# Scan loop of a Mamba mixer: drives as TensorE products of turned dtu with diagonal blocks of B, and Y summed unturned

## The chip, the cores and the metric

One core of a Trainium2 chip runs the whole program in one launch. The core has TensorE (matmul, with a weight load ahead of each), VectorE, ScalarE, GpSimd, SyncE, which here only issues DMA transfers, and 16 DMA engines. The metric is device microseconds from launch to end. The kernel before took 816.95 us, the median of 3 runs (814.16 to 817.22). Times inside the program come from one profiled execution.

## The reference, cut to what matters

The program is a chain of four residual layers: a Mamba mixer, a mixture of experts, a linear attention and the mixture of experts again. Only the mixer is touched by the change.

```
dt = softplus(dt_low @ W_dt + b_dt);  A = -exp(A_log)
dA = exp(dt[..., None] * A);  dB = dt[..., None] * Bc[:, :, None, :]
s = da_t * state + db_t * u_t           # scan over the tokens
y = einsum('blms,bls->blm', states, Cc) + x_m * D
y = y * silu(z);  out = y @ W_out
```

There are 2 batches of 2048 tokens, 256 channels and 16 states, all in float32. With dtu = dt * u, what is added to a state at token t is dtu[t, channel] * B[t, state]: this is called the drive.

## The kernel before

Tokens are worked in 4 chunks of 1024, channels in 2 blocks (k) of 128, states one by one. That makes 128 steps (step n is chunk g, block k, state s), 32 to a chunk. Channels lie on the partitions and the 1024 tokens along the free axis. Each engine has its own program in program order, written out by hand in `for n in range(STEPS)` loops; semaphores hold them together.

A step has these parts:

- ScalarE makes `decay` = exp(rate * dt), 128x1024 (`fade`, L548).
- A drive is made in PSUM, in one of two pairs of banks (`pair(n)`). Who makes it is set by the table `MAKERS`, 32 letters for the steps of a chunk. In 11 of 32 TensorE spreads B over the partitions by a matmul (`broadcast`, L895) and VectorE multiplies by dtu (`force`, L710). In 13 ScalarE, and in 4 GpSimd, multiplies the turned dtu (`dtu_T`, tokens on the partitions) by B into `drive_T` (L526, L385), and TensorE turns the eight 128x128 blocks back into PSUM by transposes (L970). In the last 4 (`lone`) GpSimd multiplies dtu by a row of B that a DMA has spread (L396).
- VectorE scans: `state` = decay * state + drive (`tensor_tensor_scan`, L734).
- GpSimd multiplies `state` by C, spread by a DMA (L415), into `product`.
- TensorE sums the products of the 16 states in PSUM. It does so three steps later (`LAG`) by eight transposes per step (`sum_state`, L946), so Y comes out turned, tokens on the partitions. ScalarE copies it out (`take_y`, L543) and TensorE turns it back (piece `back`, L875).

TensorE's program in step n is: wait until scan n-2 has ended, the drive of step n, the sum of step n-3, and then the `pieces` due in step n. Pieces are the work of the next chunk: the projections `u`, `z`, `mixed`, `v`, the turning of B and dtu (`bT`, `turn`), and `out`, the output projection of the chunk before. Lists such as `U_AT` and `V_AT` say in which step each piece stands. Two PSUM banks (`PIECE`) serve them all, so a piece waits until what was in its bank has been taken out. TensorE does its instructions strictly in this order.

A matmul whose flag `is_transpose` is set is one MATMUL instruction in the trace. An ordinary float32 matmul of the program is two: L884 has 48 matmuls in three chunks and 96 instructions, L946 has 1024 and 1024.

Of the kernel before, what the change touches and what calls it, by code (L numbers as in the profile page):

```python
# [35 lines left out]
def mamba(nc, X, ident, eps, w_tap, early, front, home, gate_w, x, W_in, conv_w, conv_b, A_log, D, W_x, W_dt, b_dt, W_out):  # L36
# [19 lines left out]
    TURNS = 3  # L56
    C_AT, B_AT = 64, 96
    SPLIT, LOW_AT, ONE_AT = 64, 64, 112
    LONES = 2
# [3 lines left out]
    with nc.cleanup_on_exit(), ExitStack() as ctx:  # L63
# [17 lines left out]
        pick_r = sb("pick_r", [P, NS, P], F32R)  # L81
# [5 lines left out]
        u = sb("u", [P, NCHUNK, KB, CHUNK])  # L87
        z = sb("z", [P, KB, CHUNK])
        dt = sb("dt", [P, KB, CHUNK])
        dtu = sb("dtu", [P, KB, CHUNK])  # L90
        b_split = sb("b_split", [P, NCHUNK, CHUNK], F32R)
        low_c = sb("low_c", [P, CHUNK])
        low = low_c[0:ONE_AT + 1]
        cb_rows = low_c[C_AT:B_AT + NS]
        carry = sb("carry", [P, KB, NS])
        decay = sb("decay", [P, RING, CHUNK])
        state = sb("state", [P, RING, CHUNK])
        product = sb("product", [P, RING, CHUNK])
# [3 lines left out]
        drive_T = sb("drive_T", [P, TURNS, CT, P])  # L102
        y_T = sb("y_T", [P, CT, P])
        b_all = sb("b_all", [P, LONES, CHUNK])
        lone_drive = sb("lone_drive", [P, LONES, CHUNK])

# [3 lines left out]
        ring = u[:, 0].rearrange("p k (t d) -> p (k t) d", d=DM)  # L110
        home["f_at"] = lambda i: ring[:, i % ring.shape[1], :]
# [4 lines left out]
        xn = decay[:].rearrange("p r (t d) -> p (r t) d", d=DM)  # L116
        pick = state[:, 0:2, :].rearrange("p a (s q) -> p (a s) q", q=P)
        w_u = product[:, 0, 0:CH]
        w_x = product[:, 2, 0:KB * (R + 2 * NS)].rearrange("p (k n) -> p k n", k=KB)
        stats = product[:, 3, 0:BATCH * TILES * 6].rearrange("p (i n) -> p i n", n=6)  # L120
        taps = product[:, 1, 0:KC * CH].rearrange("p (j c) -> p j c", j=KC)
        cb_dram = nc.dram_tensor("cb_dram", [NCHUNK, B_AT + NS - C_AT, CHUNK], F32, kind="Internal").ap()
# [25 lines left out]
        b_high = sem("b_high")  # L148
        b_ready = sem("b_ready")
# [6 lines left out]
        b_bcast = sem("b_bcast")  # L156
# [4 lines left out]
        act_drive = sem("act_drive")  # L161
        pool_drive = sem("pool_drive")
        drive_turned = sem("drive_turned")
        b_loaded = [sem(f"b_loaded{r}") for r in range(LONES)]
        lone_driven = sem("lone_driven")
        lone_decayed = sem("lone_decayed")
        c_loaded = [sem(f"c_loaded{r}") for r in range(RING)]
        decay_ready = sem("decay_ready")
        drive_ready = sem("drive_ready")
# [4 lines left out]
        y_taken = sem("y_taken")  # L174
        y_back = sem("y_back")
# [13 lines left out]
        TAKE_Y = 5  # L189
        ACT_LATER = {"u": 2, "z": 3, "mixed": 2, "v": 3, "bT": 1, "turn": 2, "f": 3}  # L190
        DVE_LATER = {"mixed": 1, "v": 3, "back": 1, "out": 1}
# [5 lines left out]
        EARLY = 3  # L197
        EAGER = 2
        SKIPS = (11, 14)

        def maker(n):
            return BY[MAKERS[n // NS % KB][n % NS]]

        def made(n, *by):

            return sum(maker(i) in by for i in range(n))

        V_AT, BACK_AT, OUT_AT, TURN_AT = ((26, 0), (23, 7), (9, 13), (31, 6))
        U_AT = ((2, 2, 4, 5), (9, 10, 10, 12), (14, 15, 16, 17), (17, 20, 21, 22))
        F_AT = (25, 26, 27, 28)
        Z_AT, MIXED_AT, BT_AT = ((15, 18, 19, 22), (25, 25), 30)

        LONE_AT = [n for n in range(STEPS) if maker(n) == "lone"]

        def beside(g):
# [3 lines left out]
            out += [("back", g, 0, t, (BACK_AT[0],)) for t in range(TB)]  # L222
            if g:
                out += [("back", g - 1, 1, t, (BACK_AT[1],)) for t in range(TB)]
                out += [("out", g - 1, 0, t, (OUT_AT[t],)) for t in range(TB)]
# [35 lines left out]
        def count_of(kind, g, k, t):  # L261
# [3 lines left out]
            if kind in ("v", "turn", "z", "back"):  # L265
                return (g * KB + k) * TB + t + 1
# [182 lines left out]
        def _(act):  # L449
# [88 lines left out]
            def take_y(h):  # L538
                if h:
                    act.wait_ge(y_back, TB * h)  # L540
# [1557 lines left out]
```

## Time and profile before

| what | value |
|---|---|
| median of 3 runs | 816.95 us (814.16 to 817.22) |
| span of the profiled execution, first to last instruction | 811.7 us |
| first scan starts, last state sum starts | 47.23 us, 447.29 us |
| TensorE busy over the span | 613.8 us (76%) |
| GpSimd busy over the span | 605.4 us (75%) |
| VectorE, ScalarE busy over the span | 560.7 us, 506.0 us |

The span is read as a start (to about 47 us), the scan loop (47 to 448 us), a short tail of the mixer, and the other layers from about 465 us. A busy TensorE in the table counts each matmul from its start to its modelled end, and those overlap; what a matmul costs in a stream is read from the distance between starts. The profiled span lies 5.25 us below the median of the runs.

### The profile page before, as it was taken

The numbers are of one execution on the slowest core, as the hardware profiler recorded it, in microseconds if no ns is written. First come the engines' busy times: TensorE is split into PE (matmuls) and PEld (weight loads), VectorE is DVE, ScalarE is ACT, GpSimd is POOL, SyncE is SP. The second block draws the span as 40 slices with busy tenths as digits, with TensorE's granted clock in tenths as the row PEclk, the third lists the DMA queues.
The fourth block names the chain that finished last, engine by engine and source line by source line (L and its number), as shares of the span: only waits on it lengthen the run. The fifth ranks groups of instructions, "written<-read, shape, count | busy, mean of one in ns | idle before, by whom it ended". The sixth has DMA issues, their size and how long they took to land. (4 is left out here: it accounts for less than half of the span.)

```text
span 811.7 us, 11414 instructions
## 1 busy us (share of the span) xinstructions
PE 613.8 (76%) x3747; PEld 460.3 (57%) x3747; DVE 560.7 (69%) x1014; ACT 506.0 (62%) x1020; POOL 605.4 (75%) x428
## 2 busy tenths in 40 slices
PE   7859999799997999967868726999443861589842
PEld 5427667487674876756657515766333750457531
DVE  5488989899898998999989588232116569822210
ACT  2478999787987889978896485433113369122400
POOL 6069999989999899998989382778860035378875
PEclk9969999799998999989999955999785995589967
DMA  5065855647455575655552093533334004153332
GB/s 158 10 203 159 253 190 158 216 158 248 168 193 179 169 234 169 191 199 201 198 182 104 2 280 85 156 36 41 40 28 108 1 1 110 25 150 43 40 37 26
DMA packets 71131, 104.52 MB, mean 129 GB/s; under 512 B 15545, under 2 KB 49122, under 8 KB 71074
## 3 DMA queue, kind: packets, MB, share of 16 engines
q1 hardware_dynamic: 59122, 93.58, 36.4%
q0 software_dynamic: 11264, 8.66, 8.0%
q10 hardware_dynamic: 688, 1.57, 0.7%
q8 instruction: 30, 0.49, 0.2%
q14 instruction: 27, 0.22, 0.1%
HBM read 90.12 MB, written 13.63 MB: 128 GB/s over the span
## 5 line engine op out<-in xcount | busy, mean ns | idle before, releaser
L415 POOL TENSOR_TENSOR product<-state,c_all 128x1024 f32<-128x1024 f32 x128 | 301.6, 2393 | 18.3 <-DVE state L734 14.4
L946 PE MATMUL m_psum<-ident,product 128*128 128x128 f32 x1024 | 138.1, 281 | 10.7 <-DVE state L734 5.7
L946 PEld LDWEIGHTS m_psum<-ident,product 128*128 128x128 f32 x1024 | 118.5, 145 | 32.8 <-issue 14.9
L734 DVE TENSOR_TENSOR_SCAN state<-decay,carry,m_psum 128x1024 f32<-128x1024 f32 x56 | 129.5, 2336 | 6.8 <-issue 4.1
L734 DVE TENSOR_TENSOR_SCAN state<-decay,m_psum 128x1024 f32<-128x1024 f32 x56 | 125.9, 2276 | 8.7 <-PE m_psum L970 3.3
L526 ACT ACTIVATE drive_T<-dtu_T,b_T 128x128 f32<-128x128 f32 x416 | 130.0, 393 | 1.2 <-PE m_psum L970 1.1
L548 ACT ACTIVATE decay<-dt,decay_rate 128x1024 f32<-128x1024 f32 x112 | 126.6, 1142 | 5.7 <-DVE state L734 4.1
L1460 ACT ACTIVATE f_f_T<-f_psum,f_b_T 128x512 f32<-128x512 f32 x64 | 44.0, 687 | 134.8 <-PE f_psum L1719 134.8
L1401 POOL DMA_INDIRECT f_got<-f_table,f_tokens x64 | 65.4, 1021 | 56.8 <-DVE f_tokens L1570 40.7
L840 PE MATMUL m_psum<-xn_T,w_tap 128*128 128x512 f32 (+2 forms) x128 | 69.4, 656 | 16.9 <-DVE dt L679 15.2
L970 PE MATMUL m_psum<-ident,drive_T 128*128 128x128 f32 x544 | 72.6, 277 | 9.2 <-DVE state L734 8.9
L970 PEld LDWEIGHTS m_psum<-ident,drive_T 128*128 128x128 f32 x544 | 62.2, 142 | 26.5 <-DVE state L734 14.0
L1694 PE MATMUL f_psum<-f_w_T,f_f_T 128*128 128x128 f32 x512 | 63.4, 284 | 8.2 <-ACT f_f_T L1460 8.2
L1694 PEld LDWEIGHTS f_psum<-f_w_T,f_f_T 128*128 128x128 f32 x512 | 61.1, 199 | 13.3 <-issue 8.6
L1586 DVE TENSOR_SCALAR f_y_T<-f_psum,f_gamma 128x512 f32<-128x512 f32 x16 | 13.0, 810 | 72.7 <-PE f_psum L1683 72.7
L1411 POOL DMA_INDIRECT between<-f_f,f_tokens x32 | 50.2, 1570 | 16.6 <-issue 8.5
L1719 PE MATMUL f_psum<-f_y_T,f_w_T 128*128 128x512 f32 x128 | 60.0, 613 | 1.8 <-DVE f_y_T L1586 1.8
L1411 POOL DMA_INDIRECT out<-f_f,f_tokens x32 | 50.4, 1574 | 14.2 <-issue 9.1
L396 POOL TENSOR_TENSOR lone_drive<-dtu,b_all 128x1024 f32<-128x1024 f32 x16 | 38.5, 2408 | 29.7 <-DMA b_all<-cb_dram 29.7
L710 DVE TENSOR_TENSOR m_psum<-m_psum,dtu 128x1024 f32<-128x1024 f32 x44 | 53.4, 1213 | 3.4 <-PE m_psum L895 3.1
L1601 DVE TENSOR_TENSOR f_f<-f_psum,f_b_all 128x512 f32<-128x512 f32 x16 | 11.0, 690 | 55.5 <-PE f_psum L1694 55.5
L840 PEld LDWEIGHTS m_psum<-xn_T,w_tap 128*128 128x128 f32 x128 | 23.2, 208 | 32.4 <-DVE dt L679 16.4
(261 smaller groups left out, 1074.9 us busy)
## 6 DMA issues: line engine op xcount, KB each, us to landing
c_all<-cb_dram SPq DMA_DIRECT2D x128, 512.0 KB, 4.2
b_all<-cb_dram SPq DMA_DIRECT2D x16, 512.0 KB, 5.1
f_table<-f_rows SPq DMA_DIRECT2D x2, 2176.0 KB, 12.3
X<-in_L_attn_a_x SPq DMA_DIRECT2D x4, 512.0 KB, 7.3
f_w_raw<-in_L_ffn_fc2s SPq DMA_DIRECT2D x1, 2048.0 KB, 17.8
between<-f_f SPq DMA_DIRECT2D x1, 2048.0 KB, 9.4
X<-between SPq DMA_DIRECT2D x4, 512.0 KB, 6.0
out<-f_f SPq DMA_DIRECT2D x1, 2048.0 KB, 9.4
```

What stands on the lines that cost most here:

```text
L415: pool.tensor_tensor(product[:, n % RING, :], state[:, n % RING, :], c_all[:, n % RING, :], ALU.mult).then_inc(product_ready, 1)
L526: act.activation(drive_T[:, turn % TURNS, i], dtu_T[:, k, i], ACT.Copy, scale=b_T[:, g % 2, i, s:s + 1]).then_inc(act_drive, 1)
L548: act.activation(decay[:, n % RING, :], dt[:, k, :], ACT.Exp, scale=decay_rate[:, k, s:s + 1]).then_inc(decay_ready, 1)
L710: dve.tensor_tensor(pair(n), pair(n), dtu[:, k, :].rearrange("p (a t) -> p a t", t=BANK), ALU.mult).then_inc(drive_ready, 1)
L734: dve.tensor_tensor_scan(state[:, n % RING, :], flat(pair(n)) if alone else decay[:, n % RING, :], lone_drive[:, made(n, "lone") % LONES, ...
L840: ins = pe.matmul(out[:, lo:hi], w_tap[:, j, k * P:(k + 1) * P], xn_T[:, first + lo:first + hi], start=(i == 0), stop=(i == KC - 1))
L946: last = pe.matmul(psum[:, Y + i // BT, i % BT * P:(i % BT + 1) * P], product[:, n % RING, i * P:(i + 1) * P], ident[:], start=(s == 0 and ...
L970: last = pe.transpose(pair(n)[:, i // BT, i % BT * P:(i % BT + 1) * P], drive_T[:, made(n, "act", "pool") % TURNS, i], ident[:])
L1401: pool.indirect_dma_start(got[:, other, t, :], None, table, bass.IndirectOffsetOnAxis(ap=tokens[:, other, t:t + 1], axis=0)).then_inc(gath ...
L1411: pool.indirect_dma_start(dst, bass.IndirectOffsetOnAxis(ap=tokens[:, e, t:t + 1], axis=0), o[:, e % AHEAD, t, :], None, compute_op=ALU.ad ...
L1694: last = pe.matmul(psum[:, OUT + r, t * DM:(t + 1) * DM], hidden[:, r, q, t * P:(t + 1) * P], w2_T[:, e, q, :], start=(q == 0), stop=(q == ...
L1719: pe.matmul(psum[:, HID + q, :], w1_T[:, e, q * P:(q + 1) * P], y_T[:, r, :], start=True, stop=True).then_inc(hidden_summed, 1)
```

## The change

Every drive is now made by TensorE. For each chunk and state a set of eight 128x128 diagonal blocks is built in `b_diag`: block i is the identity with each row scaled by B of that token, for the 128 tokens of tile i. A drive is eight ordinary float32 matmuls (`drive`, L888): weights `dtu_T[:, k, i]`, moving operand `b_diag[:, s, i]`. One set serves both channel blocks. From the second chunk on ScalarE builds 9 of the 16 sets (eight ACTIVATE each, L491), GpSimd 4 and VectorE 3 (one TENSOR_TENSOR each, L359 and L656); in the first chunk they build 5, 6 and 5. The tables `MAKERS` and `FIRST` say who and in which step.

The sum of a step (`sum_state`, L906) is two ordinary matmuls of 512 columns with the identity as weights and the product as moving operand, so Y stays unturned; the `skip` term is two more such matmuls per half chunk instead of eight of 128 columns. `take_y`, the pieces `back` and the y_T copies go away, and VectorE gates z straight from the Y banks (`gate`). The spreading of B (`broadcast`, `force`, `pick_r`, `b_split`, `b_all`, `lone_drive`) goes away. Rings get shorter: `decay` and `product` have three buffers instead of four, dtu one instead of two, `u` three instead of four. The pieces stand in other steps, and `out` is split over two steps.

```diff
-        MAKERS = ('dddqqadpadaaadad', 'qdaaqaddaapppdaa')
-        BY = {"d": "dve", "a": "act", "p": "pool", "q": "lone"}
+        MAKERS = (("a", 19), ("d", 21), ("p", 18), ("a", 29), ("a", 22), ("a", 34), ("p", 36), ("a", 23),
...
+        OUT_AT = ((2, 2, 3, 3), (2, 2, 3, 3))
...
+            def diagonal_by_pool(g, s):
                 pool.wait_ge(bT_ready, g + 1)
+                if g:
+                    pool.wait_ge(driven, PERIOD * (g - 1) + NS + s + 1)
+                pool.tensor_tensor(b_diag[:, s], ident[:].unsqueeze(1).broadcast_to([P, CT, P]),
                                    b_T[:, g % 2, :, s:s + 1].broadcast_to([P, CT, P]),
+                                   ALU.mult).then_inc(diagonal["pool"], 1)
...
                 for i in range(first, end):
+                    act.activation(b_diag[:, s, i], ident[:], ACT.Copy,
+                                   scale=b_T[:, g % 2, i, s:s + 1]).then_inc(diagonal["act"], 1)
...
+            def gate(h):
+
+                dve.wait_ge(summed, NS * (h + 1))
+                dve.wait_ge(z_ready, h + 1)
+                dve.tensor_tensor(z[:, h % KB, :], flat(psum[:, Y:Y + TB, :]), z[:, h % KB, :],
+                                  ALU.mult).then_inc(gated, 1)
...
+            def drive(n):
+                g, k, s = place(n)
+                if k == 0:
+                    by, _ = made_at(g, s)
+                    pe.wait_ge(diagonal[by], (CT if by == "act" else 1) * made(by, g, s))
+                if s == 0 and n:
+                    pe.wait_ge(dtuT_ready, KB * g + k)
+                for i in range(CT):
+                    if n == 0 and i % BT == 0:
+                        pe.wait_ge(dtuT_first, i // BT + 1)
+                    last = pe.matmul(pair(n)[:, i // BT, i % BT * P:(i % BT + 1) * P], dtu_T[:, k, i],
+                                     b_diag[:, s, i], start=(i % BT == 0), stop=(i % BT == BT - 1),
+                                     skip_group_check=True)
+                last.then_inc(driven, 1)
...
-                for i in range(CT):
-                    last = pe.matmul(psum[:, Y + i // BT, i % BT * P:(i % BT + 1) * P],
-                                     product[:, n % RING, i * P:(i + 1) * P], ident[:],
-                                     start=(s == 0 and i % BT == 0),
-                                     stop=(s == NS - 1 and i % BT == BT - 1),
-                                     is_transpose=True, skip_group_check=True)
+                for t in range(TB):
+                    last = pe.matmul(psum[:, Y + t, :], ident[:],
+                                     product[:, n % PRODUCTS, t * BANK:(t + 1) * BANK],
+                                     start=(s == 0), stop=(s == NS - 1), skip_group_check=True)
...
-                    if n < EAGER or maker(n) == "lone":
-                        pass
-                    elif maker(n) == "dve":
-                        broadcast(n)
-                    else:
...
-                            last = pe.transpose(pair(n)[:, i // BT, i % BT * P:(i % BT + 1) * P],
-                                                drive_T[:, made(n, "act", "pool") % TURNS, i], ident[:])
-                        last.then_inc(drive_turned, 1)
+                    drive(n)
```

TensorE in the late steps of the first chunk, before. A row is a line, the operation, what it writes and reads, its shape, and how many in a row; matmuls are counted as the program has them.

```order
L970 MATMUL m_psum<-ident,drive_T 128x128 x8
L946 MATMUL m_psum<-ident,product 128x128 x8
L895 MATMUL m_psum<-b_split,pick_r 128x512 x2
L946 MATMUL m_psum<-ident,product 128x128 x8
L970 MATMUL m_psum<-ident,drive_T 128x128 x8
L941 MATMUL m_psum<-skip,u 128x128 x4
L946 MATMUL m_psum<-ident,product 128x128 x8
```

The same engine in the same part of the program with the change:

```order
L888 MATMUL m_psum<-b_diag,dtu_T 128x128 x8
L906 MATMUL m_psum<-product,ident 128x512 x2
L888 MATMUL m_psum<-b_diag,dtu_T 128x128 x8
L906 MATMUL m_psum<-product,ident 128x512 x2
L825 MATMUL m_psum<-ident,low_c 128x16 x8
L888 MATMUL m_psum<-b_diag,dtu_T 128x128 x8
L906 MATMUL m_psum<-product,ident 128x512 x2
```

Eight transposes of the drive, or two broadcasts, have become eight ordinary matmuls in every step, and the eight transposes of the sum have become two ordinary matmuls of 512 columns.

TensorE at the start of the second chunk, with the change (L835 turns dtu, L820 is the projection `v`, L843 `out`, L803 `u`):

```order
L820 MATMUL m_psum<-low_c,w_dt 128x512 x2
L888 MATMUL m_psum<-b_diag,dtu_T 128x128 x8
L906 MATMUL m_psum<-product,ident 128x512 x2
L888 MATMUL m_psum<-b_diag,dtu_T 128x128 x8
L906 MATMUL m_psum<-product,ident 128x512 x2
L843 MATMUL m_psum<-w_out,z 128x128 x8
L888 MATMUL m_psum<-b_diag,dtu_T 128x128 x8
L843 MATMUL m_psum<-w_out,z 128x128 x8
L888 MATMUL m_psum<-b_diag,dtu_T 128x128 x8
L906 MATMUL m_psum<-product,ident 128x512 x4
L803 MATMUL m_psum<-xn_T,w_tap 128x512
```

The same place before (L875 is the piece `back`, L884 `out`, L840 `u`):

```order
L840 MATMUL m_psum<-xn_T,w_tap 128x512
L895 MATMUL m_psum<-b_split,pick_r 128x512 x2
L946 MATMUL m_psum<-ident,product 128x128 x8
L870 MATMUL m_psum<-ident,dtu 128x128 x8
L970 MATMUL m_psum<-ident,drive_T 128x128 x8
L946 MATMUL m_psum<-ident,product 128x128 x8
L875 MATMUL m_psum<-ident,y_T 128x128 x8
```

`out` now stands in steps 2 and 3 of a chunk, right behind the last sum of the chunk before, where before Y was first turned back.

VectorE at its first scans, before (L710 is `force`, L734 the scan):

```order
L703 TENSOR_TENSOR dtu<-dt,u 128x1024
L710 TENSOR_TENSOR m_psum<-m_psum,dtu 128x1024
L734 SCALAR_TENSOR_TENSOR state<-decay,m_psum 128x1024
L710 TENSOR_TENSOR m_psum<-m_psum,dtu 128x1024
L734 SCALAR_TENSOR_TENSOR state<-decay,m_psum 128x1024
```

and with the change (L692 is the scan, L656 builds a set of diagonal blocks):

```order
L640 TENSOR_TENSOR dtu<-dt,u 128x512
L635 SCALAR_TENSOR_TENSOR dt<-m_psum,dt 128x512
L640 TENSOR_TENSOR dtu<-dt,u 128x512
L692 SCALAR_TENSOR_TENSOR state<-decay,m_psum 128x1024
L656 TENSOR_TENSOR b_diag<-ident,b_T 128x1024
L692 SCALAR_TENSOR_TENSOR state<-decay,m_psum 128x1024
```

The multiplications by dtu ahead of the scans are gone, and the set for the second state is built between the first scan and the second.

## Rows read from the trace of the kernel before

**Rows 1.** The page's first part: busy us, share of the span, instructions.

```profile
PE 613.8 (76%) x3747; PEld 460.3 (57%) x3747; DVE 560.7 (69%) x1014; ACT 506.0 (62%) x1020; POOL 605.4 (75%) x428
```

**Rows 2.** Loop by stretches: us, busy (count) by engine, granted clock, DMA.

```profile
core 0: us, PE busy (x) PEld busy (x) DVE busy (x) ACT busy (x) POOL busy (x), PEclk, DMA share, GB/s
45.00:145.00 100.00, 89.39 (x520) 62.85 (x520) 91.74 (x51) 91.42 (x174) 94.81 (x42) 0.91 0.60 196
145.00:245.00 100.00, 91.66 (x566) 69.24 (x566) 91.53 (x50) 85.36 (x163) 95.48 (x43) 0.93 0.57 194
245.00:345.00 100.00, 92.75 (x584) 68.63 (x583) 92.32 (x52) 89.34 (x172) 96.24 (x43) 0.97 0.59 187
345.00:447.00 102.00, 77.89 (x550) 64.50 (x549) 96.77 (x100) 86.24 (x173) 95.82 (x43) 0.95 0.50 176
```

**Rows 3.** Waits in the loop, 45 to 447 us: total us, times, longest.

```profile
POOL product L415 <- DVE state L734: 14.4, 17, 1.6
...
PE m_psum L840 <- DVE dt L679: 15.2, 3, 5.6
```

**Rows 4.** TensorE's timeline: start, us of the group, operation, count.

```profile
173.75 1.95 PE L884 MATMUL m_psum<-w_out,z 128*128 128x128 f32 x16
175.53 1.02 PE L840 MATMUL m_psum<-xn_T,w_tap 128*128 128x512 f32 x2
176.40 1.04 PE L970 MATMUL m_psum<-ident,drive_T 128*128 128x128 f32 x8
177.27 1.04 PE L946 MATMUL m_psum<-ident,product 128*128 128x128 f32 x8
178.14 1.88 PE L840 MATMUL m_psum<-xn_T,w_tap 128*128 128x511 f32 x4
179.86 1.03 PE L970 MATMUL m_psum<-ident,drive_T 128*128 128x128 f32 x8
```

**Rows 5.** TensorE's timeline in the first mixture of experts.

```profile
522.68 3.84 PE L1694 MATMUL f_psum<-f_w_T,f_f_T 128*128 128x128 f32 x32 [0.86 <-ACT f_f_T L1460]
526.35 0.60 PE L1683 MATMUL f_psum<-ident,f_got 128*128 128x128 f32 x4
```

**Rows 6.** Groups by line and form: busy us, mean ns, idle before.

```profile
L415 POOL TENSOR_TENSOR product<-state,c_all 128x1024 f32<-128x1024 f32 x128 | 301.6, 2393 | 18.3 <-DVE state L734 14.4 <-issue 3.4
...
L526 ACT ACTIVATE drive_T<-dtu_T,b_T 128x128 f32<-128x128 f32 x416 | 130.0, 393 | 1.2 <-PE m_psum L970 1.1
L734 DVE TENSOR_TENSOR_SCAN state<-decay,carry,m_psum 128x1024 f32<-128x1024 f32 x56 | 129.5, 2336 | 6.8 <-issue 4.1 <-PE m_psum L970 0.6
L548 ACT ACTIVATE decay<-dt,decay_rate 128x1024 f32<-128x1024 f32 x112 | 126.6, 1142 | 5.7 <-DVE state L734 4.1 <-DVE dt L679 1.4
...
L840 PE MATMUL m_psum<-xn_T,w_tap 128*128 128x512 f32 x104 | 56.4, 653 | 16.9 <-DVE dt L679 15.2 <-DVE xn_T L636 0.9 <-ACT xn_T L463 0.8
L710 DVE TENSOR_TENSOR m_psum<-m_psum,dtu 128x1024 f32<-128x1024 f32 x44 | 53.4, 1213 | 3.4 <-PE m_psum L895 3.1
...
L396 POOL TENSOR_TENSOR lone_drive<-dtu,b_all 128x1024 f32<-128x1024 f32 x16 | 38.5, 2408 | 29.7 <-DMA b_all<-cb_dram 29.7
...
L385 POOL TENSOR_TENSOR drive_T<-dtu_T,b_T 128x1024 f32<-128x1024 f32 x16 | 31.0, 1938 | 0.0
...
L375 POOL TENSOR_TENSOR dtu<-dt,u 128x1024 f32<-128x1024 f32 x7 | 16.9, 2418 | 0.0
```

**Rows 7.** Granted clock in two stretches around the second chunk's start.

```profile
155.00:162.00 7.00, 6.91 (x21) 4.61 (x22) 4.54 (x3) 4.08 (x7) 7.00 (x4) 0.55 0.40 152
162.00:200.00 38.00, 38.00 (x257) 29.51 (x256) 35.88 (x20) 30.48 (x68) 34.25 (x16) 1.00 0.58 197
```

**Rows 8.** Timeline: the first scan, the last state sum, and the gate behind it.

```profile
47.23 2.29 DVE L734 TENSOR_TENSOR_SCAN state<-decay,m_psum 128x1024 f32<-128x1024 f32 x1
...
447.29 1.04 PE L946 MATMUL m_psum<-ident,product 128*128 128x128 f32 x8
...
450.53 1.29 DVE L769 TENSOR_TENSOR z<-m_psum,z 128x512 f32<-128x512 f32 x2 [3.22 <-PE m_psum L998]
```

More of the change, by code:

```diff
@@ L572, in _ @@
                     act.activation(decay_rate[:], decay_rate[:], ACT.Exp).then_inc(rate_exp, 1)
+            for n in range(1, EAGER):
+                fade(n)
             for n in range(STEPS):
@@ L607, in _ @@
                     soften(g + 1, 0)
-                for ahead, first in ((EARLY - 1, CT // 2), (EARLY, 0)):
-                    if n + ahead < STEPS and maker(n + ahead) == "act":
-                        drive_by_act(n + ahead, first, first + CT // 2)
+                for of, which in made_in("act", n - SPREAD):
+                    diagonal_by_act(of, which, CT // 2, CT)
+                for of, which in made_in("act", n):
+                    diagonal_by_act(of, which, 0, CT // 2)
+                    if not SPREAD:
+                        diagonal_by_act(of, which, CT // 2, CT)
             act.preload_act_table(ACT.Sqrt)
             front["root"](act, 2)
-            take_y(HALVES - 1)
             front["normalise"](act, "a", 2 * QUARTER, 3 * QUARTER)
@@ L810, in wait_free @@
                     pe.wait_ge(dt_ready, KB * g + k + 1)
-                elif kind == "back":
-                    pe.wait_ge(gated, KB * g + k + 1)
                 elif kind == "out":
@@ L891, in _ @@
                 pe.matmul(psum[:, PIECE, 0:P], ident[:], ident[:], start=True, stop=True)
-            def broadcast(n):
-                g, k, s = place(n)
-                for t in range(TB):
-                    last = pe.matmul(pair(n)[:, t, :], pick_r[SPLIT:P, s, :],
-                                     b_split[SPLIT:P, g % 2, t * BANK:(t + 1) * BANK],
-                                     start=True, stop=True)
-                last.then_inc(b_bcast, 1)
-            assert all(maker(n) == "dve" for n in range(EAGER))
             for g in range(TB):
@@ L907, in _ @@
                     turn(TB)
-                if kind == "bT":
+                if kind == "turn" and t == 0:
                     for g in range(3 * TB, BATCH * L // BANK):
@@ L920, in _ @@
                     pe.wait_ge(w_all_ready, 1)
-                    pe.wait_ge(constants, 7)
-                for i in range(KC if kind == "u" else KB if kind == "mixed" else 1):
+                    pe.wait_ge(constants, 3)
+                for i in range({"u": KC, "mixed": KB}.get(kind, 1)):
                     unit(piece, number, i)
@@ L994, in _ @@
             pe.wait_ge(front["taken"]["a"], 4)
-            for t in range(TB):
-                pe.wait_ge(y_taken, count_of("back", last, 1, t))
-                for j in range(BT):
-                    done = pe.transpose(psum[:, PIECE + t, j * P:(j + 1) * P], y_T[:, BT * t + j, :], ident[:])
-                done.then_inc(y_back, 1)
             for t in range(TB):
```

392 lines of the change are left out of this document (165 added, 227 removed).

## The prediction

> **What bounds the kernel now.** I read the busy shares first, then the stretches of the loop, then the waits in it, and last TensorE's timeline. The busy shares name TensorE and GpSimd, 76% and 75% of the span [rows 1]; that is a mean over stages, and the change lies in the scan loop alone. In the loop GpSimd is busy 94 to 96% of every stretch, VectorE and TensorE about 90% [rows 2]. The waits decide: in 402 us GpSimd's product waits 14.4 us for the scan, and TensorE waits 15.2 us three times over for dt, at chunk starts [rows 3]. So GpSimd sets the pace, at about 97 us per chunk: a quarter of 301.6 + 38.5 + 31.0 + 16.9 us for products, lone drives, turned drives and dtu [rows 6]. From the first scan at 47.2 us to the end of the last state sum (447.29 + 1.04 = 448.3 us) the loop takes 401 us, 100 per chunk [rows 8].
>
> TensorE is less full than its busy column says. That column gives a 512-column instruction 653 ns [rows 6], but in the timeline the next group starts 0.87 us behind a pair of them, and one pair is one matmul of the program [rows 4]. Read so, start to start:
>
> - eight transposes take 0.87 us (176.40 to 177.27, and again to 178.14) [rows 4];
> - eight ordinary 128x128 matmuls, sixteen instructions, take 1.78 us (173.75 to 175.53) [rows 4]; the mixture of experts has 32 such instructions in 3.67 us, 1.84 us for sixteen [rows 5];
> - one ordinary matmul of 512 columns takes 0.87 us (175.53 to 176.40; two take 1.72 us, 178.14 to 179.86) [rows 4].
>
> The point for a reader is that a float32 transpose is half as dear as a float32 matmul of the same shape, and that the change replaces the first by the second.
>
> **The change part by part.** *TensorE.* Now a step costs 0.87 us for the sum and, in 17 of 32 steps, 0.87 us for turning the drive. With the change every step has eight ordinary matmuls for the drive (1.78 us) and two of 512 columns for the sum (1.74 us): 3.52 us. No step is spared. All of TensorE's work in the loop:
>
> - drives 128 x 1.78 = 227.8; sums 128 x 1.74 = 222.7; skip terms 16 x 0.87 = 13.9;
> - pieces at 0.87 us a 512-column matmul: u 48, z 16, mixed 12, v 14, together 90, or 78.3;
> - turning dtu 7 x 0.87 = 6.1; out 6 x 1.78 = 10.7; B (three times eight small transposes, taken at 0.87) 2.6; the next layer's first turns 1.7.
>
> The sum is 563.8 us. Its bounds come from the same rows: a pair of instructions can't be taken below the transposes' pace (0.109 us each, so 1.74 us for sixteen), which with 0.86 us for 512 columns gives 555 us; at the experts' 1.84 us it is 571. I take the middle since out [rows 4] is the same kind of stream in the same loop.
>
> *The other engines, per chunk.* GpSimd keeps 32 products (2.393 us), builds 4 sets (nearest row the turned drive, 1.938 us, same size and same broadcast operand) and makes dtu twice (2.418 us): 89 us. VectorE has 32 scans of 2.336 us and about eight operations of 1.21 us (three sets, two gates, two dt, one addition): 85 us. ScalarE has 32 decays of 1.142 us and 72 blocks of 0.393 us, 65 us, and about 20 us of evictions and activations that stay (its busy time in the loop [rows 2] less its 112 decays and 416 drive blocks [rows 6], by four, is 24, and the Y copies go) [rows 6]. TensorE has 141 us. So what the change takes from GpSimd (97 to 89 us) and VectorE (the 44 multiplications of 1.213 us [rows 6]) is worth nothing: they wait for TensorE. For the same reason it does not matter that the split in the table is 9, 4 and 3 rather than 8, 6 and 2. The cover is over 50 us a chunk for each of them.
>
> *Waits on TensorE.* Its order is drive n, sum n-3, pieces. Drive n needs scan n-2. Scan n-2 can start when drive n-2 ends and takes 2.34 us; drive n begins 1.74 + 3.52 = 5.3 us after drive n-2 ended. That is 2.9 us to spare, and the product of step n-3 has more. So in the steady part the order costs nothing. Where it does:
>
> - First steps. The set of the second state is made by VectorE behind the first scan, so TensorE waits about 2.29 + 1.21 = 3.5 us between the first two drives, and some more for the third: 5 us (0 if the first scan overlaps better, 9 if GpSimd's set of the third state comes after its first product and hurts too).
> - Chunk starts, three. `out` stands right behind the last sum of the old chunk, and needs `gate`, a VectorE operation on PSUM of 1.21 us [rows 6] that waits for that sum: about 1.6 us each with the handoffs, 5 us in all. Queued behind out are drive 3 of the chunk and its scan. In exchange the 15.2 us of waiting for dt [rows 3] lie under TensorE's longer steps.
> - Banks. Two banks serve all pieces, and each eviction stands two of ScalarE's steps later. A step is now 3.5 us, so ScalarE is done in time except around its table loads: 3 us in all, between 0 and 15.
> - The end: the last scan, product and sum follow each other (2.34 + 2.39 + 1.74 = 6.5 us after the last drive), with 5.2 us of sums in hand, so 1 to 3 us, taken as 3.
>
> Together 16 us, between 5 and 35.
>
> *Before and behind the loop.* The first drive on TensorE can begin about where the first scan began (47.2 us), since turning dtu, an eviction and the drive come ahead of the scan, while dtu is made in halves. Behind the loop Y needs no copy and no turning back: the gate started 2.2 us after the last sum ended (450.53 against 448.33 [rows 8]) and can now follow it, so 2.1 us are gained.
>
> *The clock.* In the loop TensorE was granted 0.91 to 0.97 of full speed [rows 2]; it fell to 0.55 in 155 to 162 us, after a wait for dt, and was 1.00 in 162 to 200 us, where most instructions were transposes [rows 7]. All prices above are from stretches at full clock, and a TensorE that never idles long gives no reason for less.
>
> **The sum.** 47.2 + 563.8 + 16 = 627.0 us for the end of the last sum, against 448.3: +178.7. Less 2.1 in the tail: +176.6, on a span of 811.7 us: 988.3. The median lies 5.25 us above the span; with that, **993 us**. Everything behind the mixer is taken as unchanged.
>
> A rule of the Trainium skill speaks for less: "TensorE: Matmul & The Clock Gate", in "Back-to-back issue gap", puts a sustained stream of weight loads and matmuls at about 81 ns a matmul of 128 columns and 131 ns of 512. By it the 2048 drive instructions and 544 of 512 columns (sums and skips) would take an estimated 166 + 71 = 237 us, not 464. The rows have 111 and 430 ns, in full streams at full clock, and I go by them.
>
> **The rivals.**
>
> 1. *Faster: TensorE isn't the bound.* If an ordinary matmul of the drive cost what a transpose costs (0.87 us for eight) and a 512-column one half of its 0.87 us, a step would be 1.74 us and TensorE's chunk 32 x 1.74 and 28 us of pieces and skips, 84 us. GpSimd would bound at 89 us instead of 97: the loop gains some 32 us in four chunks, 785 us. It decides where TensorE's chunk falls to today's 100 us, which means 2.2 us a step, not 3.52. For it speaks only that the operands are a diagonal and an identity, and no row shows that the data matter; the skip term already multiplies by a diagonal. Chance 0.02. The Trainium skill's page named above, "TensorE: Matmul & The Clock Gate", would with its 81 and 131 ns lead here too.
> 2. *A partial gain on TensorE.* Weight loads and matmuls of alternating shapes overlap better than in the rows, or some of the work is not what I count; a third off the drives and sums would be -150 us, 10% off is -45 us: 900 to 967 us. Against it: the rows of different lines agree within 4%. Chance 0.06.
> 3. *TensorE waits as well.* One more microsecond a step, from late evictions or sets built late, adds 128 us, a third of that some 40: 1030 to 1110 us. Against it are the 2.9 us to spare in each step. Chance 0.07.
> 4. *The clock drops at chunk starts.* In 155 to 162 us seven microseconds ran at 0.55 [rows 7]. If each of four chunk starts idles TensorE by 5.6 us, as today's longest wait [rows 3], and then runs 7 us at about half clock, that is 4 x 9 = 36 us less the 5 counted: 1024 us. Chance 0.05.
>
> **How the numbers follow.** My forecast, with TensorE as the bound at the prices of the rows, has 0.80; the rivals have the other 0.20. Low end: 555 us of work and 5 us of waits, 47.2 + 560 - 448.3 - 2.1 = +156.8, so 974; I take 966 for a somewhat better overlap. High end: 571 + 35, +202.8, so 1020; I take 1024, which takes in rival 4. The range is 966 to 1024 us. About 0.5% (4 us) is what a measurement of this kernel can tell from no change. Faster has 0.02, the same 0.01, slower 0.97.
>
> **What would show it.** In the changed kernel's trace: sixteen drive instructions start to start in 1.78 us and a sum in 1.74 us; TensorE without idle time through the loop except near 1.6 us at chunk starts; steps of 3.5 us without pieces; GpSimd, VectorE and ScalarE near 60% in the loop and waiting for TensorE; the last sum at about 627 us; granted clock near 1.00. The prediction is wrong if the drives or the 512-column sums come faster than their rows, or if TensorE's idle time in the loop is far from 16 us.

## The result and the profile after

The changed kernel takes **990.23 us** (median of 4 runs, 987.99 to 991.96) against 817.09 us for the kernel before in the same session (814.16 to 817.3): a ratio of 1.2133, with a 95% interval of 1.2099 to 1.2166. The forecast was 993 us, in a range of 966 to 1024. Ratios, here and below, are taken over undisturbed runs; a median over all runs of a kernel can lie above what its ratio says, and does once below.

Busy time on the page of the changed kernel, against [rows 1]:

```profile
PE 832.7 (84%) x4491; PEld 587.7 (59%) x4491; DVE 535.7 (54%) x978; ACT 453.6 (46%) x837; POOL 579.1 (58%) x410
```

TensorE goes from 613.8 to 832.7 us, and GpSimd, VectorE and ScalarE do less than before. That is still a mean over stages. The scan loop in stretches shows which engine is full, in the columns of [rows 2]:

```profile
core 0: us, PE busy (x) PEld busy (x) DVE busy (x) ACT busy (x) POOL busy (x), PEclk, DMA share, GB/s
47.00:147.00 100.00, 94.32 (x467) 63.73 (x468) 57.77 (x29) 53.69 (x88) 58.67 (x25) 0.97 0.30 96
147.00:247.00 100.00, 98.59 (x519) 67.55 (x518) 57.71 (x28) 51.26 (x94) 62.56 (x28) 1.00 0.37 122
247.00:347.00 100.00, 100.00 (x529) 68.55 (x529) 62.96 (x29) 56.54 (x98) 65.84 (x28) 1.00 0.36 122
347.00:447.00 100.00, 98.59 (x502) 65.85 (x502) 51.53 (x26) 50.16 (x76) 53.17 (x24) 1.00 0.33 106
447.00:547.00 100.00, 98.59 (x550) 70.19 (x550) 67.87 (x63) 53.49 (x99) 70.72 (x32) 1.00 0.39 131
547.00:627.00 80.00, 80.00 (x438) 56.85 (x437) 50.76 (x46) 39.41 (x54) 51.38 (x41) 1.00 0.31 107
sum 580.00, PE 570.09 PEld 392.73 DVE 348.60 ACT 304.55 POOL 362.35; mean PE 95.02 PEld 65.45 DVE 58.10 ACT 50.76 POOL 60.39
...
50.00:54.00 4.00, 4.00 (x19) 3.84 (x18) 0.18 (x1) 2.67 (x3) 0.00 (x0) 0.53 0.00 0
```

In [rows 2] GpSimd was busy 94 to 96% of every stretch and the other three engines 76 to 95%. Now TensorE alone is full, 570.09 of 580 us or 98%, and the other three stand at 53 to 62% (ScalarE 304.55, VectorE 348.60 and GpSimd 362.35 us, in the row of sums). In the row of 50 to 54 us the granted clock is near half; behind the first stretch every row of the loop has 1.00. The groups by line (busy us, mean ns, idle before) say whom the others wait for:

```profile
L379 POOL TENSOR_TENSOR product<-state,c_all 128x1024 f32<-128x1024 f32 x128 | 312.1, 2441 | 214.7 <-DVE state L692 160.5
...
L888 PE MATMUL m_psum<-b_diag,dtu_T 128*128 128x128 f32 x2048 | 251.3, 276 | 4.5 <-POOL b_diag L359 2.1
L906 PE MATMUL m_psum<-product,ident 128*128 128x512 f32 x512 | 239.5, 593 | 0.0
L692 DVE TENSOR_TENSOR_SCAN state<-decay,m_psum 128x1024 f32<-128x1024 f32 x64 | 146.2, 2286 | 120.3 <-PE m_psum L888 91.3
L692 DVE TENSOR_TENSOR_SCAN state<-decay,carry,m_psum 128x1024 f32<-128x1024 f32 x64 | 150.0, 2346 | 101.5 <-PE m_psum L888 78.3
```

GpSimd's product waited 14.4 us for the scan before [rows 3] and 160.5 us now; the scans wait 170 us for the drive, which is made on TensorE. The chain is drive, scan, product, and its head is TensorE, whose own two groups hardly wait.

TensorE's timeline gives the prices (start, modelled duration, line, count): the first drives, the steady part, the second chunk's start, and the end of the loop with VectorE's gate behind it.

```profile
50.10 3.62 PE L888 MATMUL m_psum<-b_diag,dtu_T 128*128 128x128 f32 x16
53.51 2.02 PE L820 MATMUL m_psum<-low_c,w_dt 113*128 113x512 f32 x4
57.28 2.05 PE L888 MATMUL m_psum<-b_diag,dtu_T 128*128 128x128 f32 x16 [1.75 <-DVE b_diag L656]
61.47 3.81 PE L888 MATMUL m_psum<-b_diag,dtu_T 128*128 128x128 f32 x32 [2.13 <-POOL b_diag L359]
65.94 2.05 PE L888 MATMUL m_psum<-b_diag,dtu_T 128*128 128x128 f32 x16 [0.66 <-DVE state L692]
...
161.74 1.95 PE L888 MATMUL m_psum<-b_diag,dtu_T 128*128 128x128 f32 x16
163.52 1.88 PE L906 MATMUL m_psum<-product,ident 128*128 128x512 f32 x4
165.24 1.95 PE L888 MATMUL m_psum<-b_diag,dtu_T 128*128 128x128 f32 x16
...
204.66 1.88 PE L906 MATMUL m_psum<-product,ident 128*128 128x512 f32 x4
207.95 2.02 PE L843 MATMUL m_psum<-w_out,z 128*128 128x128 f32 x16 [1.41 <-DVE z L664]
...
621.15 1.89 PE L1098 MATMUL m_psum<-xn_T,w_tap 128*128 128x256 f32 x8
...
622.88 1.88 PE L906 MATMUL m_psum<-product,ident 128*128 128x512 f32 x4
624.60 1.89 PE L1098 MATMUL m_psum<-xn_T,w_tap 128*128 128x256 f32 x8
...
624.80 1.29 DVE L733 TENSOR_TENSOR z<-m_psum,z 128x512 f32<-128x512 f32 x2 [2.19 <-PE m_psum L906]
```

A drive takes 1.78 us from start to start (161.74 to 163.52), a sum 1.72 us (163.52 to 165.24), a step 3.50 us. These are the ordinary matmuls' prices of [rows 4]. The last sum ends at 624.60 us, where the next line starts. TensorE's waits, all those of the loop (total us, times, longest):

```profile
PE m_psum L835 <- DVE dt L635: 4.8, 1, 4.8
PE m_psum L843 <- DVE z L664: 4.2, 3, 1.4
PE m_psum L888 <- POOL b_diag L359: 2.1, 1, 2.1
PE m_psum L888 <- DVE b_diag L656: 1.7, 1, 1.7
PE m_psum L835 <- DVE dtu L640: 0.7, 1, 0.7
PE m_psum L888 <- DVE state L692: 0.7, 1, 0.7
```

The three waits for dt at chunk starts, 15.2 us in [rows 3], are gone; in their place stand the three for z, where `out` follows the last sum. The wait for dt that is left comes ahead of the first drive.

### The profile page after: what moved, and what is told of

Read it like the earlier page. It is cut to its first block and busy times, and to the rows that moved or that the text cites. A ratio compares the mean times of both kernels' runs of the same rounds, so it can differ in the third digit from the quotient of the medians.

```text
span 990.2 us, 12465 instructions
## 1 busy us (share of the span) xinstructions
PE 832.7 (84%) x4491; PEld 587.7 (59%) x4491; DVE 535.7 (54%) x978; ACT 453.6 (46%) x837; POOL 579.1 (58%) x410
## 5 line engine op out<-in xcount | busy, mean ns | idle before, releaser
L379 POOL TENSOR_TENSOR product<-state,c_all 128x1024 f32<-128x1024 f32 x128 | 312.1, 2441 | 214.7 <-DVE state L692 160.5
L888 PEld LDWEIGHTS m_psum<-b_diag,dtu_T 128*128 128x128 f32 x2048 | 248.2, 193 | 54.6 <-issue 50.9
L888 PE MATMUL m_psum<-b_diag,dtu_T 128*128 128x128 f32 x2048 | 251.3, 276 | 4.5 <-POOL b_diag L359 2.1
L906 PE MATMUL m_psum<-product,ident 128*128 128x512 f32 x512 | 239.5, 593 | 0.0
L692 DVE TENSOR_TENSOR_SCAN state<-decay,m_psum 128x1024 f32<-128x1024 f32 x64 | 146.2, 2286 | 120.3 <-PE m_psum L888 91.3
L692 DVE TENSOR_TENSOR_SCAN state<-decay,carry,m_psum 128x1024 f32<-128x1024 f32 x64 | 150.0, 2346 | 101.5 <-PE m_psum L888 78.3
L509 ACT ACTIVATE decay<-dt,decay_rate 128x1024 f32<-128x1024 f32 x128 | 145.2, 1142 | 82.1 <-DVE state L692 77.7
L906 PEld LDWEIGHTS m_psum<-product,ident 128*128 128x128 f32 x512 | 89.5, 191 | 73.2 <-issue 72.9
L491 ACT ACTIVATE b_diag<-ident,b_T 128x128 f32<-128x128 f32 x256 | 80.6, 387 | 33.2 <-PE m_psum L888 33.1
L803 PE MATMUL m_psum<-xn_T,w_tap 128*128 128x512 f32 (+2 forms) x128 | 60.1, 615 | 1.7 <-DVE xn_T L597 0.9
L1350 POOL DMA_INDIRECT out<-f_f,f_tokens x32 | 50.3, 1572 | 14.4 <-issue 9.1
L359 POOL TENSOR_TENSOR b_diag<-ident,b_T 128x1024 f32<-128x1024 f32 x18 | 35.6, 1991 | 25.3 <-ACT b_T L464 25.3
L803 PEld LDWEIGHTS m_psum<-xn_T,w_tap 128*128 128x128 f32 x128 | 25.0, 197 | 33.5 <-issue 32.4
L1658 PEld LDWEIGHTS f_psum<-f_y_T,f_w_T 128*128 128x128 f32 x128 | 24.1, 199 | 26.9 <-issue 24.6
```

The lines of the kernel that those rows point to most:

```text
L379: pool.tensor_tensor(product[:, n % PRODUCTS, :], state[:, n % RING, :], c_all[:, n % RING, :], ALU.mult).then_inc(product_ready, 1)
L491: act.activation(b_diag[:, s, i], ident[:], ACT.Copy, scale=b_T[:, g % 2, i, s:s + 1]).then_inc(diagonal["act"], 1)
L509: act.activation(decay[:, n % DECAYS, :], dt[:, k, :], ACT.Exp, scale=decay_rate[:, k, s:s + 1]).then_inc(decay_ready, 1)
L692: dve.tensor_tensor_scan(state[:, n % RING, :], decay[:, n % DECAYS, :], flat(pair(n)), 0.0 if starts_batch(g) else carry[:, k, s:s + 1], ...
L803: ins = pe.matmul(out[:, lo:hi], w_tap[:, j, k * P:(k + 1) * P], xn_T[:, first + lo:first + hi], start=(i == 0), stop=(i == KC - 1))
L888: last = pe.matmul(pair(n)[:, i // BT, i % BT * P:(i % BT + 1) * P], dtu_T[:, k, i], b_diag[:, s, i], start=(i % BT == 0), stop=(i % BT == ...
```

## The experiments

The theory: in the loop TensorE is the only bound, and the kernel pays the full stream price of 2048 drive and 512 sum instructions. The rivals: part of that time is waiting on sets or on the order of TensorE's work, or the price in the trace is inflated by poor overlap. The medians of the kernel before were 815.57 to 816.61 us in these sessions.

**The sum's price.** The changed kernel with the sum by eight transposes again. Y stays turned and is used so, so the output is not the reference's.

```diff
-                for t in range(TB):
-                    last = pe.matmul(psum[:, Y + t, :], ident[:],
-                                     product[:, n % PRODUCTS, t * BANK:(t + 1) * BANK],
...
+                for i in range(CT):
+                    last = pe.matmul(psum[:, Y + i // BT, i % BT * P:(i % BT + 1) * P],
+                                     product[:, n % PRODUCTS, i * P:(i + 1) * P], ident[:],
...
+                                     is_transpose=True, skip_group_check=True)
```

> The changed kernel with the sum of a step made by eight transposes again (0.87 us) instead of two ordinary matmuls of 512 columns (1.72 us); Y is left turned and is not turned back, so that part is left out. Theory 1 (TensorE's instruction stream is the bound of the loop, at the prices of the rows): 128 x 0.85 = 109 us less, about 881 us, a step without pieces at 2.65 us. Rival (the hand-over from drive to scan to the drive two steps later bounds): a step stays near 3.5 us, over 970 us. Rival (transposes let the clock drop): the step gains less than 0.85 us and the granted clock in the loop falls under 0.95.

Measured: 885.2 us, ratio to before 1.0846 [1.0803, 1.0889]; 105 us less than the change. TensorE's timeline in this kernel:

```profile
160.58 1.04 PE L906 MATMUL m_psum<-ident,product 128*128 128x128 f32 x8
161.46 1.95 PE L888 MATMUL m_psum<-b_diag,dtu_T 128*128 128x128 f32 x16
163.24 1.04 PE L906 MATMUL m_psum<-ident,product 128*128 128x128 f32 x8
164.12 1.95 PE L888 MATMUL m_psum<-b_diag,dtu_T 128*128 128x128 f32 x16
```

The sum went from 1.72 to 0.88 us and the drive stayed at 1.78; 128 steps of 0.84 us are 107.5 us. The price was real and paid almost in full.

**The drive's price.** The changed kernel with each drive as eight transposes of the turned dtu; B is left out of the drives.

```diff
-                    last = pe.matmul(pair(n)[:, i // BT, i % BT * P:(i % BT + 1) * P], dtu_T[:, k, i],
-                                     b_diag[:, s, i], start=(i % BT == 0), stop=(i % BT == BT - 1),
...
+                    last = pe.transpose(pair(n)[:, i // BT, i % BT * P:(i % BT + 1) * P],
+                                        dtu_T[:, k, i], ident[:])
```

> The changed kernel with eight transposes of the turned dtu in place of the drive's eight ordinary matmuls; the factor B is left out, the sets of diagonal blocks are still built and waited for. Theory 1: 128 x (1.78 - 0.87) = 117 us less, about 873 us. If the drive were cheap because its moving operand is a diagonal, the gain would be well under 117 us. Rival (hand-over bounds): over 970 us.

Measured: 875.93 us, 1.0733 [1.0692, 1.0773]; 114 us less than the change, where 128 x 0.91 = 116.5 us were to be saved.

```profile
164.41 1.04 PE L888 MATMUL m_psum<-ident,dtu_T 128*128 128x128 f32 x8
165.28 1.88 PE L905 MATMUL m_psum<-product,ident 128*128 128x512 f32 x4
167.00 1.04 PE L888 MATMUL m_psum<-ident,dtu_T 128*128 128x128 f32 x8
```

The drive now takes 0.87 us, the sum stays at 1.72.

**The drive twice.** The opposite direction: each drive issued twice into the same banks, so the drives are doubled.

```diff
-                    last = pe.matmul(pair(n)[:, i // BT, i % BT * P:(i % BT + 1) * P], dtu_T[:, k, i],
...
+                    for again in range(2):
+                        last = pe.matmul(pair(n)[:, i // BT, i % BT * P:(i % BT + 1) * P], dtu_T[:, k, i],
...
```

> The changed kernel with every drive issued twice over (the drives are doubled, so the output is not the reference's). Theory, TensorE bounds the loop and sixteen drive instructions cost 1.78 us in a stream: 128 x 1.78 = 228 us more than the changed kernel's 990, 1218 us. Rival, some of the drive's time in the trace is waiting or poor overlap and a second pass comes cheaper: at the transposes' pace of 0.87 us it would be 111 us more, 1101 us.

Measured: 1218.62 us, 1.4927 [1.4846, 1.5008]; 228.4 us more than the change, against 228 expected. No slack took up any of it, so no cheaper overlap hides in the drive.

**The sets.** The sets of diagonal blocks built in the first chunk only; later chunks use that chunk's B.

```diff
-        MADE = {by: sorted((made_at(g, s)[1], g, s) for g in range(CHUNKS) for s in range(NS)
+        MADE = {by: sorted((made_at(g, s)[1], g, s) for g in range(1) for s in range(NS)
...
-                if k == 0:
+                if k == 0 and g == 0:
```

> The changed kernel with the sets of diagonal blocks built in the first chunk alone and used again in the other three, so B of the later chunks is left out: 27 sets less on ScalarE (216 ACTIVATE of 0.387 us, 84 us), 12 on GpSimd (24 us), 9 on VectorE (11 us). Theory 1 (these engines wait for TensorE): 987 to 992 us, within 0.3%. Rival (building the sets delays decays, scans or products on the path): 10 to 40 us less.

Measured: 988.77 us, 1.2109 [1.2071, 1.2146], the change's time. On its page the three engines that build them do 14 to 61 us less than in the changed kernel:

```profile
PE 831.0 (84%) x4491; PEld 587.1 (59%) x4491; DVE 522.1 (53%) x969; ACT 392.2 (40%) x621; POOL 548.6 (55%) x398
```

Building the sets of the later chunks is hidden under TensorE.

**The order of TensorE's work.** The changed kernel with the pieces `u` and `z` spread over more steps.

```diff
-        U_AT = ((4, 4, 4, 4), (4, 4, 4, 4), (7, 7, 7, 7), (10, 10, 11, 11))
-        Z_AT = (7, 11, 12, 12)
+        U_AT = ((4, 4, 5, 5), (5, 6, 6, 6), (9, 9, 9, 10), (10, 11, 11, 11))
+        Z_AT = (7, 12, 12, 13)
```

> The changed kernel, nothing left out, with the same spreading of u and z. Theory 1 (TensorE's stream is full, so the order of its work does not matter): 987 to 993 us, within 0.4%. Rival (clumps cost here too, as in both_short): 10 to 25 us less.

Measured: 989.32 us, 1.2122 [1.2081, 1.2163]. With TensorE full, this other order of its work changed nothing.

**Both prices halved.** Sum by transposes and drive by transposes together (both changes of the output as above). If nothing but TensorE's price makes the change slow, this should beat the kernel before.

> Both of the edits at once (B and the turning back of Y left out). Theory 1: TensorE's chunk falls from 141 to 84 us and GpSimd with 89 us becomes the bound, so not 226 us less but about 195: 785 to 805 us, GpSimd over 93% busy in the loop. If TensorE's gains simply add: 765 us. If hand-overs bound from there on: over 820 us.

Measured: 821.82 us, 1.0092 [1.0048, 1.0136]. A miss. The two halves fall 219 us together (105 + 114) and only 168 came. The loop in stretches, in this kernel:

```profile
147.00:247.00 100.00, 91.62 (x615) 72.38 (x614) 81.28 (x40) 73.22 (x124) 86.97 (x38) 0.98 0.48 164
247.00:347.00 100.00, 91.62 (x628) 72.41 (x626) 81.83 (x40) 74.75 (x126) 88.60 (x38) 1.00 0.52 167
347.00:447.00 100.00, 85.10 (x656) 74.10 (x657) 94.46 (x79) 73.48 (x110) 94.77 (x43) 0.98 0.55 188
```

No engine is full over the first two; only in the last do VectorE and GpSimd come near 95%. That fits the recorded rival, hand-overs between the engines. The kernel's waits from 60 to 440 us (total, times, longest) go round in a ring, from GpSimd and ScalarE to VectorE, from VectorE to TensorE and from TensorE to GpSimd:

```profile
POOL product L379 <- DVE state L692: 36.6, 28, 3.7
...
ACT decay L509 <- DVE state L692: 32.4, 31, 3.7
DVE state L692 <- issue: 26.2, 11, 6.6
DVE state L692 <- PE m_psum L888: 20.4, 17, 3.8
...
PE m_psum L905 <- POOL product L379: 13.1, 26, 1.2
```

I first put this down to clumps of pieces: at 171.60 us TensorE has 7.03 us of `u` in a row, and the scans wait behind the drive behind it. So the same kernel ran with the spreading of `u` and `z` shown above.

> both_short with the projections u and z spread: two of u's matmuls in each of nine steps instead of eight in step 4 and four in steps 7, 10 and 11. Theory (what kept both_short at 822 us where 785 to 805 was expected is clumps: TensorE does 6.9 us of u in one step, the next drive is queued behind it, and VectorE, with drives made at most two ahead, runs dry): 790 to 810 us. Rival (the shorter rings or the wait for the scan two steps back bound every step): 818 to 825 us, unchanged.

Measured: 1.0056 [1.0005, 1.0108], or 820 us by this ratio (the median of all 10 runs is 828.29), where 1.0092 stood without the spreading; the intervals overlap, and even the lower end, about 816 us, lies above the 790 to 810 that I expected. The clumps were not the main cause.

**Shorter rings in the kernel before.** The other suspect was an edit that the prediction priced at nothing by leaving it out: `decay` and `product` with three buffers. It can be tried alone in the kernel before, which has four; there the sums and drives stay as they were.

```diff
+    DECAYS = 3
+    PRODUCTS = 3
...
-                if n >= RING:
-                    pool.wait_ge(summed, n - RING + 1)
+                if n >= PRODUCTS:
+                    pool.wait_ge(summed, n - PRODUCTS + 1)
...
-                before = n - RING
+                before = n - DECAYS
```

> The kernel before with three buffers of decay and of product in use instead of four, nothing else. Theory, rings of three are what kept the kernel with both halves short at 822 us instead of 785 to 805, since an engine then has less room ahead of its neighbour: 825 to 850 us here. Rival, the fourth buffer is hardly used, as the three-step lag of the sums and the two pairs of banks bind first: 813 to 821 us.

Measured: 842.85 us, 1.0318 [1.0276, 1.0361]; 26 us slower. Waits in this kernel, 47 to 440 us:

```profile
ACT decay L550 <- DVE state L736: 32.1, 34, 2.9
...
POOL product L417 <- DVE state L736: 23.1, 25, 1.6
...
POOL product L417 <- PE m_psum L948: 12.9, 6, 2.9
```

ScalarE's decay waited 4.1 us for the scan with four buffers [rows 6] and waits 32.1 with three, 34 times instead of 3; GpSimd now also waits for sums. These 26 us are of the size that is missing in the kernel with both prices halved, 17 to 37 us above 785 to 805, and that kernel has nearly the same wait for decay, 32.4 us in 31 waits. In that kernel itself the rings were not lengthened, so their share there is inferred, not shown. Which of the two rings matters more was not told apart by itself; the last experiment bears on it.

**The sum alone, in the kernel before.** The other half of the change alone: the sum as two matmuls of 512 columns in the kernel before (Y then goes through the turning that is no longer due, so the output is not the reference's).

```diff
-                for i in range(CT):
-                    last = pe.matmul(psum[:, Y + i // BT, i % BT * P:(i % BT + 1) * P],
-                                     product[:, n % RING, i * P:(i + 1) * P], ident[:],
...
+                for t in range(TB):
+                    last = pe.matmul(psum[:, Y + t, :], ident[:],
+                                     product[:, n % RING, t * BANK:(t + 1) * BANK],
```

> The kernel before with the sum alone made as in the change: two matmuls of 512 columns a step instead of eight transposes (Y is then turned as before, so the output's Y is turned and the sum part is not undone). TensorE's real work in the loop rises from about 321 us (401 us of loop) by 109 us to 430 us. Theory 1: the first 80 us are absorbed, the rest is paid, with its waits some 30 to 55 us: 847 to 872 us. Rival (TensorE's work adds to the path of each step): +109 us, 926 us. Rival (hidden): under 825 us.

Measured: 882.0 us, 1.0819 [1.0778, 1.086]; 66 us more, against 30 to 55 expected. Stretches of this kernel:

```profile
147.00:247.00 100.00, 96.94 (x371) 52.46 (x370) 78.19 (x41) 71.54 (x143) 79.62 (x35) 0.98 0.49 168
247.00:347.00 100.00, 97.06 (x377) 53.22 (x376) 80.07 (x44) 73.51 (x137) 80.76 (x36) 0.98 0.46 156
```

The sum adds 128 x 0.85 = 109 us to TensorE, and the slack that TensorE had takes up 43 of it, against the 80 that I had counted. Unturned sums alone make TensorE the fullest engine, 97% busy in these stretches.

**A version to beat both.** Sets for a few states only, in the kernel before: a drive by diagonal blocks costs GpSimd nothing and TensorE 0.9 us more than a turned one. Two states by sets (11 and 12, built by ScalarE), paid for in memory by three products and two turned drives:

```diff
-    TURNS = 3
+    TURNS = 2
+    PRODUCTS = 3
...
-        MAKERS = ('dddqqadpadaaadad', 'qdaaqaddaapppdaa')
+        MAKERS = ('dddqqadpadaggdad', 'qdaaqaddaapggdaa')
```

> The kernel before with two of the 16 states (11 and 12) of each chunk driven by sets of diagonal blocks that ScalarE builds (in place of its two drives for the first channel block and of GpSimd's two for the second), nothing left out; to fit, product has three buffers and drive_T two. Per chunk GpSimd loses 2 x 1.94 = 3.9 us of 97, TensorE gets 4 x 0.91 = 3.6 us, within its slack. VectorE stays at about 95 us a chunk. Theory 1: 2 to 4 us per chunk, 803 to 812 us. Rival (the shorter rings stall GpSimd or ScalarE more than this gives): 818 to 835 us.

Measured: 866.0 us, 1.0629 [1.0596, 1.0663]. A miss. Its trace names the ring of turned drives, for which ScalarE waits 74 us. So that ring alone was cut in the kernel before:

```diff
-    TURNS = 3
+    TURNS = 2
```

> The kernel before with two buffers of turned drive in use instead of three, nothing else. Theory, the short ring of turned drives made the hybrid slow (ScalarE waited 74 us for TensorE there): 840 to 870 us. Rival, the hybrid was slow for another reason, its ring of three products or its sets: 815 to 825 us here.

Measured: 873.46 us, 1.0702 [1.0659, 1.0745]; 57 us slower for one buffer less. The wait in this kernel's trace:

```profile
ACT drive_T L526 <- PE m_psum L970: 81.2, 21, 9.2
```

In [rows 6] the same line waits 1.1 us for TensorE. With the ring back at three and one state by a set (12):

```diff
+    PRODUCTS = 3
...
-        MAKERS = ('dddqqadpadaaadad', 'qdaaqaddaapppdaa')
+        MAKERS = ('dddqqadpadaagdad', 'qdaaqaddaappgdaa')
```

> The kernel before with the drives of one state of 16 made as in the change, from a set that ScalarE builds; three buffers of product instead of four pay for it, the ring of turned drives stays at three. GpSimd loses a turned drive per chunk, 4 x 1.94 = 8 us; TensorE gains 8 x 0.9 = 7 us. Theory, GpSimd is the bound and the missing product buffer costs nothing: 806 to 812 us. Rival, the missing product buffer or TensorE's two longer steps a chunk stall GpSimd: 816 us or more.

Measured: 816.17 us, 1.0006 [0.9984, 1.0028], the time of the kernel before, and again a miss. The 8 us that GpSimd was spared did not show. GpSimd's product now waits 20.0 us for the scan, against 14.4 [rows 3]: VectorE, in [rows 2] within 4 points of GpSimd, is next in line. This kernel has three products beside four decays, so that ring can have cost it about 8 us at most, which points to the decays for most of the 26 above; that is argued, not shown. No version here beats the kernel before.

## Why the prediction was right, and where its steps missed

- **TensorE takes over as the bound: right.** It is 98.6 to 100% busy in the loop behind the first hundred microseconds, and three edits that only changed its prices moved the time by 105, 114 and 228 us, where 107.5, 116.5 and 228 were to be expected. The other half of this step, GpSimd as what sets the pace before, is not shown: sparing it 8 us gained nothing, though with one product buffer less.
- **The prices: right.** Drive 1.78 us as counted, sum 1.72 against 1.74. The rows of transposes, of ordinary matmuls and of 512 columns in the trace of before were enough. The Trainium skill's rule of 81 and 131 ns ("TensorE: Matmul & The Clock Gate", "Back-to-back issue gap"), which the prediction set against them, did not hold: 1.78/16 is 111 ns and 1.72/4 is 430 ns an instruction, and the drive issued twice cost the same 111 ns again. Another page fits: the Trainium skill, "FP8 and Floating Point Precision", in "TensorE Precision Notes", has a true float32 product take four passes through the array. At the full level of 2.4 GHz, and if a column takes one cycle, that gives an estimate of 8 x 4 x 128 columns, 1.71 us a drive, and 2 x 4 x 512, 1.71 us a sum; the trace agrees within 5% (1.78 and 1.72).
- **The work in the loop: right within 2 us.** Counted again with the prices of the changed kernel's rows it is 562.2 us, against 563.8. Sums are 2.5 us cheaper, skips and pieces 1 us, and the next layer's work among the last drives and sums is 3.6 us instead of 1.7: beside its first turns a projection (L1098, 621.15 to 622.88) stands ahead of the last sum, which the prediction had not counted.
- **The first drive at 47.2 us: missed by 2.9 us.** It starts at 50.10. dt and dtu are made in halves on VectorE, and TensorE waits 4.8 us for dt ahead of turning dtu. It turns both halves before the first drive, and the second half of dtu is ready only at about 49.1:

```profile
47.39 1.69 DVE L640 TENSOR_TENSOR dtu<-dt,u 128x512 f32<-128x512 f32 x1
...
49.22 1.09 PE L835 MATMUL m_psum<-ident,dtu 128*128 128x128 f32 x4 [0.68 <-DVE dtu L640]
```

- **Waits, 16 us: 12.3 us by the trace** (50.10 to 624.60 less the work). The first steps cost 7.0 instead of 5: 1.6 for the first drive at half clock (50.10 to 53.51, 3.41 us), 2.1 and 2.4 for the sets of the second and third state, 0.9 for a scan. Chunk starts cost 4.7 us (3 x 1.57, from 204.66 + 1.72 to 207.95), as counted. The banks, counted at 3, cost nothing: no piece waits for its eviction. The end, also 3, costs 0.1, since the next layer's work, counted above, fills it. Some 0.5 us are left without a place. In the steady part nothing waits, as forecast.
- **The end of the last sum: 624.60 us against 627.0**, that is 2.9 for the start, -1.6 for work, -3.7 for waits.
- **The tail, -2.1 us: right where it was argued, wrong in the sum.** The gate starts at 624.80, 0.04 us behind the modelled end of the last sum (622.88 + 1.88) instead of 2.2 [rows 8]. But from there to the end it is 365.4 us, against 361.2 before (811.7 - 450.53). The 4.2 us lie in the other layers; the spans of this kernel's four runs reach from 986.2 to 990.2 us, so they are of the size of the scatter, and nothing here tells them apart from it.
- **5.25 us from span to median: wrong.** The median lies at the profiled span itself (990.23 against 990.2). A run of this kernel takes 1.7 to 1.8 us more than its own span; the rest of the 5.25 was that the profiled execution of before was a quick one (811.7 + 1.8 is 813.5, against the median of 816.95). The profiled one here, 991.96 us, was the slowest of four. This (-5.2), the end of the last sum (-2.4) and the tail (+4.3) partly cancel, by luck: the total is nearer than its terms.
- **Other engines cost nothing: right for the sets and the order** (sets built once, pieces spread: no change). The prediction did not speak of the rings of three. Behind a full TensorE nothing can be seen of them; in the kernel before the same cut of `decay` and `product` costs 26 us.
- **Rival 1's time: wrong by its own condition.** With both prices at the transposes' level the kernel takes 822 us, not 785, and no engine is full all through its loop; that the rings of three are the reason is inferred. Cheaper matmuls alone would not have made this change faster.
- **The other rivals' ranges: not all follow from their own prices.** A third off drives and sums, -150 us, is 843 us and outside the 900 to 967 of rival 2; one microsecond more a step is 1121 us, above the 1110 of rival 3. The forecast does not rest on either, and neither came: the drives and sums have their prices and the steady steps wait for nothing.
- **The clock: right.** 1.00 in every stretch behind 147 us; the one drop is at the first drive, and no chunk start shows one.

## What to carry to other kernels

Before giving an engine the work of two others, price it from that engine's own stream, start to start, by each kind of instruction: a float32 transpose on TensorE costs half of a float32 matmul of the same shape, so moving a block by a matmul with an identity or a diagonal doubles it. Slack is smaller than an engine's idle time makes it look: of 109 us more for TensorE, before, 43 were taken up where 80 had been counted. Once one engine is full, work taken from the others is worth nothing, as the sets show. A buffer taken from a ring can be dear where no engine is full: 26 us and 57 us here, for one buffer less in two rings and in one.

## What the hardware showed that I had not expected

- The granted clock, of its two levels 1.2 and 2.4 GHz, is the full one (1.00) in a stretch where most instructions are transposes (162 to 200 us of the kernel before [rows 7]) as in those with hardly any (the stretches above). It is near half, 0.53, in 50 to 54 us, where a drive takes 3.41 us instead of 1.78, behind TensorE's wait of 4.8 us for dt; so it was, at 0.55, behind a wait of 5.6 us for dt in the kernel before ([rows 3] and [rows 7]). Behind the waits of 1.6 us at the three chunk starts it stays at 1.00.
- The drive's instructions load new weights for each 128 columns and cost 111 ns; the sums' load for each 512 columns and cost 430 ns. Four of the first take 445 ns for the same 512 columns, so by this estimate three more instructions, with their weight loads, cost 15 ns, about 5 ns each.
